# Vertical interpolation as two fp32r products of split operands instead of one fp32 product

### What does this kernel compute?

```python
# layer 0, after the clusters and the mixture
pre_up = gate[:, :, None, None] * x + x              # (8, 256, 64, 64)
up = jnp.repeat(pre_up, 2, axis=1) * w_up[None, :, None, None]
rows = up[:, :, y0, :] * (1 - fy)[:, None] + up[:, :, y1, :] * fy[:, None]   # vertical interpolation
y  = rows[:, :, :, x0] * (1 - fx) + rows[:, :, :, x1] * fx + sx              # horizontal, and the input
# layer 1
y = y + bias
y = sep_upfirdn(y, 2 * up_filter, up=2, down=1)
y = leaky_relu(y, 0.2) * sqrt(2)
y = sep_upfirdn(y, down_filter, up=1, down=2)
```

### What was edited?

The 64 rows are loaded twice, onto both halves of the partitions. ScalarE rounds all of them to fp32r; on the upper half VectorE then subtracts the rounded rows from the rows, which leaves the low parts there. GpSimd splits the weights `lin` (the same 64 rows on both halves) once into a high and a low part. Two fp32r products, with the high and with the low weights, take the place of the fp32 product. The split of block q+2 stands at the sixth pair of block q; those of the first two blocks stand in rounds 4 and 5 of the mixture fit.

```diff
+                low_parts = [sb(f"low_parts{i}", [P, IN_LOWS * WO], F32R) for i in range(2)]
+                lin_h, lin_l = (sb(f"lin_{part}", [P, H], F32R) for part in "hl")
...
                     def load_low(q):
                         if q >= 2:
-                            sp.wait_ge(lin_mm, q - 1)
+                            sp.wait_ge(low_split, q - 1)
...
-                        sp.dma_start(low[q % 2][0:HO], lows[:, at:at + IN_LOWS, :]).then_inc(low_loaded[q % 2], 16)
+                        for half in range(2):
+                            sp.dma_start(low[q % 2][half * HO:(half + 1) * HO], lows[:, at:at + IN_LOWS, :]).then_inc(low_loaded[q % 2], 16)
...
                     for q in range(BLOCKS):
-                        store(2 * q)
                         if q + 2 < BLOCKS:
                             load_low(q + 2)
+                        store(2 * q)
...
-                    for i in range(2):
-
-                        nc.gpsimd.memset(low[i][HO:P], 0.0).then_inc(low_cleared, 1)
-                    pool.wait_ge(low_cleared, 2)
+                    nc.gpsimd.tensor_copy(lin_h[:], const("lin")).then_inc(lin_split, 1)
+                    pool.wait_ge(lin_split, 1)
+                    nc.gpsimd.tensor_tensor(lin_l[:], const("lin"), lin_h[:].bitcast(F32), ALU.subtract).then_inc(lin_split, 1)
...
                     def lin(q):
 
-                        if q < 2:
-                            pe.wait_ge(low_cleared, q + 1)
-                        pe.wait_ge(low_loaded[q % 2], 16 * (q // 2 + 1))
+                        pe.wait_ge(lin_split, 2)
+                        pe.wait_ge(low_split, q + 1)
                         if q >= 1:
                             pe.wait_ge(lin_out, q)
-                        pe.matmul(lin_acc[:], const("lin"), low[q % 2][:].rearrange("p c w -> p (c w)"),
-                                  start=True, stop=True).then_inc(lin_mm, 1)
+                        pe.matmul(lin_acc[:], lin_h[:], low_parts[q % 2][:], start=True, stop=False)
+                        pe.matmul(lin_acc[:], lin_l[:], low_parts[q % 2][:], start=False, stop=True).then_inc(lin_mm, 1)
...
-                        if r == 4:
+                        if r == 5:
                             lin(0)
...
                 def _(act):
+                    def high_low(q):
+                        act.wait_ge(low_loaded[q % 2], 32 * (q // 2 + 1))
+                        if q >= 2:
+                            act.wait_ge(lin_mm, q - 1)
+                        nc.scalar.activation(low_parts[q % 2][:], low[q % 2][:].rearrange("p c w -> p (c w)"), ACT.Copy).then_inc(low_high, 1)
...
-                        if r == 5:
+                        if r in (3, 4):
+                            high_low(r - 3)
+                        if r == 6:
                             lin_copy(0)
...
                         if u >= 2:
                             result(u - 2)
+                        if u % IN_PAIRS == 5 and u // IN_PAIRS + 2 < BLOCKS:
+                            high_low(u // IN_PAIRS + 2)
...
                 def _(v):
...
+                    def split_low(q):
+                        v.wait_ge(low_high, q + 1)
+                        rest = low_parts[q % 2][HO:P]
+                        v.tensor_tensor(rest, low[q % 2][HO:P].rearrange("p c w -> p (c w)"), rest.bitcast(F32), ALU.subtract).then_inc(low_split, 1)
...
                         v.tensor_reduce(sums[:, :, 0:2 * K], prod[:], AX.X, ALU.add).then_inc(summed, 1)
 
+                        if r in (3, 4):
+                            split_low(r - 3)
                         v.wait_ge(total, r + 1)
...
                         if u >= 1:
                             dn1_low(u - 1)
+                        if u % IN_PAIRS == 5 and u // IN_PAIRS + 2 < BLOCKS:
+                            split_low(u // IN_PAIRS + 2)
```

More of the change, by code:

```diff
@@ L795, in mixture_and_resample @@
                 low_loaded = [sem(f"low_loaded{i}") for i in range(2)]
-                low_cleared = sem("low_cleared")
+                lin_split = sem("lin_split")
+                low_high = sem("low_high")
+                low_split = sem("low_split")
                 res_stored = [sem(f"res_stored{i}") for i in range(RESULTS)]
```

### Where does the old version spend its time?

One profiled execution on the slowest core, in us unless ns is written; L12 is line 12 of the kernel. 1 busy time (PEld: TensorE's weight loads), 2 busy tenths in 40 slices (PEclk: granted clock), 3 DMA queues, 4 the chain that ended last, 5 costly groups with the idle time before them and its releaser, 6 DMA issues.

```text
span 1568.8 us, 32013 instructions; the slowest of 8 cores (1563.8 to 1568.8 us)
## 1 busy us (share of the span) xinstructions
PE 1429.6 (91%) x11547; PEld 1232.2 (79%) x11547; DVE 975.8 (62%) x2059; ACT 823.8 (53%) x1683; POOL 618.6 (39%) x967
## 2 busy tenths in 40 slices
PE   3997994109999999999999999999999999999998
PEld 1455432008999999999999999999999999999998
DVE  1224414876666666666666666666666666666675
ACT  0110011105666666666666666666666666666665
POOL 2630000105444444444444444444444444444441
PEclk9997997559999999999999999999999999999999
DMA  9997696001222222222222222222222222222111
GB/s 283 329 332 257 208 342 197 0 0 44 58 58 58 58 58 58 58 61 69 58 58 58 58 58 58 58 58 58 58 61 68 66 67 72 59 58 58 32 28 41
DMA packets 112411, 145.94 MB, mean 93 GB/s; under 512 B 20608, under 2 KB 86144, under 8 KB 104064
## 3 DMA queue, kind: packets, MB, share of 16 engines
q1 hardware_dynamic: 112256, 143.90, 31.0%
HBM read 106.14 MB, written 37.75 MB: 92 GB/s over the span
## 4 chain that ended last, share of the span: by engine, by line
PE 77%; issue 3%; DVE 3%; ACT 0%; POOL 0%; DVEq 0%; POOLq 0%
PE bank L976 29%; PE twin L954 12%; PE bank L986 12%; PE bank L964 11%; PE twin L964 11%; PE bank L924 2%; DVE prod L1131 0%; DVE maha L1118 0%; DVE sums L1135 0%; DVE wdiff L1114 0%; ACT sq L1013 0%; DVE diff L1105 0%; PE bank L941 0%; POOL lift L897 0%; DVE top L1129 0%
## 5 line engine op out<-in xcount | busy, mean ns | idle before, releaser
L976 PE MATMUL bank<-down_t,leaky 128*128 128x128 f32 x4096 | 498.4, 275 | 0.2 <-DVE leaky L1193 0.2
L976 PEld LDWEIGHTS bank<-down_t,leaky 128*128 128x128 f32 x4096 | 478.9, 191 | 0.7 <-DVE leaky L1193 0.4
L904 POOL TENSOR_TENSOR x_l<-x_sum,x_h 128x256 fp32r<-128x256 f32 x256 | 188.0, 734 | 674.2 <-ACT x_h L1034 674.2
L1193 DVE SCALAR_TENSOR_TENSOR leaky<-twin,slope_t 128x512 f32<-128x512 f32 x256 | 177.1, 692 | 344.7 <-ACT slope_t L1047 344.7
L1040 ACT ACTIVATE dn_h<-bank 128x512 fp32r<-128x512 f32 x256 | 153.4, 599 | 304.7 <-PE bank L976 304.7
L1200 DVE TENSOR_TENSOR up_l<-twin,up_h 128x512 fp32r<-128x512 f32 x256 | 177.1, 692 | 36.7 <-ACT up_h L1028 3.7
L1028 ACT ACTIVATE up_h<-twin 128x512 fp32r<-128x512 f32 x256 | 153.2, 598 | 64.4 <-PE twin L954 64.4
L1184 DVE SCALAR_TENSOR_TENSOR x_sum<-lift,coef,img 128x128 f32<-128x128 f32 x512 | 181.8, 395 | 0.0
L1193 DVE SCALAR_TENSOR_TENSOR leaky<-bank,slope_t 128x512 f32<-128x512 f32 x256 | 177.2, 692 | 0.0
L1206 DVE TENSOR_TENSOR dn_l<-bank,dn_h 128x512 fp32r<-128x512 f32 x256 | 174.3, 681 | 1.6 <-ACT dn_h L1040 1.6
L1047 ACT ACTIVATE slope_t<-bank 128x512 f32<-128x512 f32 x256 | 153.4, 599 | 27.1
(11 more groups left out here) (218 smaller groups left out, 2307.6 us busy)
## 6 DMA issues: line engine op xcount, KB each, us to landing
rows<-in_x_first SPq DMA_DIRECT2D x32, 1024.0 KB, 23.3
rows<-in_x_own SPq DMA_DIRECT2D x32, 1024.0 KB, 15.7
out<-res SPq DMA_DIRECT2D x64, 512.0 KB, 3.5
conv_dram<-own_px SPq DMA_DIRECT2D x8, 512.0 KB, 16.7
low<-conv_dram SPq DMA_DIRECT2D x32, 128.0 KB, 4.0
img<-in_x_own SPq DMA_DIRECT2D x32, 0.5 KB, 7.0
cst<-in_consts SPq DMA_DIRECT2D x1, 447.0 KB, 4.8
filter_at<-in_consts SPq DMA_DIRECT2D x1, 256.0 KB, 18.2
```

The costliest lines, as they stand in the source:

```text
L904: nc.gpsimd.tensor_tensor(x_l[u % 3][:], x_sum[u % 3][:], x_h[u % 3][:].bitcast(F32), ALU.subtract).then_inc(x_low, 1)
L976: mm = pe.matmul(d1_acc[u % 2][:, at:at + W], leaky[u % 2][k][:, i, j * P:(j + 1) * P], down_t[:, k, :], start=(k == j == i == 0), stop=(k ...
L1193: v.scalar_tensor_tensor(out=leaky[u % 2][k][:].rearrange("p i h -> p (i h)"), in0=u2_acc[k][:], scalar=GAIN, in1=slope_t[k][:], op0=ALU.m ...
```

### What were the times without the change?

| | before |
|---|---|
| median of 3 runs | 1569.99 us |
| profiled execution, its own time | 1570.98 us |
| span of its slowest core | 1568.8 us (cores 1563.8 to 1568.8) |
| granted TensorE clock, 384 us to the end | 1.00 |
| busy share of the span: PE, DVE, ACT, POOL | 91%, 62%, 53%, 39% |
| PE busy, 0 to 300 us and 300 to 384 us | 213.74 and 35.98 us |
| PE busy, 384 to 1560 us | all of it |
| DVE, ACT, POOL busy, 560 to 1000 us | 301.34, 284.62, 204.55 of 440 us |
| DMA, 560 to 1000 us | 23% busy, 61 GB/s |
| PE waits listed, 450 to 1500 us | none |

### Faster or slower?

The edit hardly moved the run time (+0.34%).

The changed kernel takes 1575.03 us (median of 7 runs) against 1568.3 us (median of 7) for the kernel before; some executions, two of the 7 changed and one of the 7 before among them, lie in a slower state of the chip (one die at a lower clock), and every ratio here leaves them out. The ratio of the two is 1.0034, with a 95% interval of 1.0023 to 1.0045: slower by 5.3 us.

A forecast was written before the change was run, and what follows sets the result against it. The prediction took TensorE, busy without a gap from 384 us on, to set the time; 1570 - 12 (products) + 9 (stalls) + 1 (mixture stage) = 1568 us, expected between 1558 and 1576, with chance 0.98 for within 2%.

The forecast's parts named there:

- 12 us saved: Vertical products on TensorE: two fp32r products in place of one fp32 product save 0.39 us for each of 31, 12 us.
- the sum: Whole kernel: 1570 - 12 + 9 + 1 = 1568 us, no change that counts.
- two of 0.51 us: Vertical fp32 product on TensorE: its cost of 0.84 us was called less than its two records of 0.51 us.
- the subtraction delays up_l by 0.4 to 0.55 us: VectorE between dn_l and up_l: TensorE stands still 0.2 to 0.4 us in each of 30 blocks, 9 us come back.
- the way to slower: Loop over blocks: ScalarE's conversion delays up_h and the subtraction; 0.6 us stall per block, 18 us against 12 saved, 1577 us.
- 1 us on VectorE's serial chain in the mixture stage: Mixture stage: two subtractions, where VectorE waits for a sum over partitions, add about 1 us to its serial chain.

### Why the forecast of a small gain became a small loss

The kernel got slower by 5 us because the new subtraction on VectorE stands where TensorE had 0.12 us to spare: right ahead of `up_l`, the low part of the first upsampling. It makes `up_l` 0.62 us late, and the products of TensorE that wait for it are late by 0.51 us, once in each of 30 blocks of 8 pairs: 15 us. The two fp32r products save 0.37 us in each of 31 blocks, 11 us. Another 1.5 us were lost at the start of the loop, where TensorE's clock rises later. Point by point:

- **Forecast: the fp32 product costs 0.84 us in the loop, two fp32r products cost 0.45 us, 12 us saved.** Right in size. The pair with the vertical product went from 5.44 to 5.07 us, 0.37 us or 11.4 us in all. With the products kept and the rounding and the subtraction left out of the loop (its products then read stale rows) the kernel took 1559 us against 1569.7 us. One reading beside the sum was off: the fp32 product's row of 1.02 us spans two overlapping records of 0.59 us each, not two of 0.51 us; the sum doesn't use it. The Trainium skill, "FP8 and Floating Point Precision", TensorE Precision Notes, says that true FP32 takes four passes through the array; the trace comes near: 0.84 us for the fp32 product of 512 columns is 3.7 times the 0.23 us from one fp32r product of 512 columns to the next.
- **Forecast: the subtraction delays up_l by 0.4 to 0.55 us, with 0.18 us of room, so that TensorE stands still for 0.2 to 0.4 us a block: 9 us.** The mechanism was right and this is the term that was mis-sized: 0.51 us a block, 15 us, which is more than the products save and turns the gain into a loss. Both halves were off the same way. The delay is 0.62 us: up_l starts 1.43 us after `dn_l`, the operation that stood right ahead of it, against 0.82 us in a pair without the subtraction. In VectorE's full stream operations start 0.61 us apart and overlap a little; here the subtraction started 0.71 us after dn_l and up_l 0.72 us after the subtraction, each only when its predecessor had ended. With 0.61 us twice and 0.18 us of room the delay would have been 0.40 us and the stall 0.22 us (an estimate from these intervals), the low end of the forecast; the lost overlap adds 0.21 us. And the room was 0.12 us, which adds 0.06 us: the end of the operand's row and the start of the waiting product lie 0.06 us apart even when the product waits for nothing else.
- **The runs that show that the place was nearly the whole cost.** The kernel before took 1569.7 us beside these runs. With the rounding and the subtraction two pairs later, ahead of the pair in which TensorE has the vertical products to do, the kernel took 1558.7 us, 0.6% less than the kernel before. With only the subtraction moved into a wait of VectorE it took 1560.3 us. With rounding and subtraction in their place but one fp32 product kept, which does not read what they write, it took 1582.7 us, with the same stall. The Trainium skill, "Perfetto Trace Analysis", Optimization Strategies, tells the reader to work on the engine for which TensorE waits; the traces agree, though here that engine is only 64% busy and what helped was its order.
- **Forecast, as the way to slower: ScalarE's rounding makes up_h and the subtraction late, 0.6 us a block.** The size was close, the culprit was another. ScalarE's rounding made `up_h`, the high part of the first upsampling, 0.16 us late, but with the subtraction out of the way only 0.05 us of a block's stall was left, 0.16 less the room of 0.12 us; and the subtraction itself didn't wait for the rounding, which had ended 0.26 us before it started.
- **Forecast: 1 us on VectorE's serial chain in the mixture stage.** Too much: from one sum over partitions to the next, the two rounds with a subtraction take 9.21 us against 9.13 us, 0.08 us each and 0.16 us in all.
- **Not in the sum: the clock at the start of the loop.** The granted clock there is 0.50 (1.2 GHz) and rises to 1.00 (2.4 GHz) 4.1 to 5.7 us into the loop in the kernel before, 6.1 to 8.6 us in the changed one (8 cores each; 4.5 and 7.9 us on core 0). The shorter products leave TensorE a gap of 0.56 us while it is at the lower level. When the two products of that pair were done twice, the gap was gone, the clock rose 4.0 to 5.5 us into the loop and the first block took 37.1 us in place of 38.6 us: these are the 1.5 us. With the split kept and one fp32 product, it also rose early (4.1 to 5.4 us); with the two fp32r products and no split in the loop, late (7.4 to 9.1 us). The Trainium skill, "TensorE: Matmul & The Clock Gate", Part 1, says that the clock follows how busy the array has been recently; by that rule the gap delays the rise, and the traces agree.

In sum the forecast was 12 us saved, 9 and 1 us paid: 2 us shorter. Of the loop, 11.4 us were saved, 15.4 us paid to the stall and about 1.5 us to the clock, which makes 5.5 us longer; it measured 5.8 us longer on the median core.

### What carries over to other kernels?

When an engine fills its time and another feeds it, an operation put on the feeder costs about its length less the room at the very place where it stands, even where the feeder is busy for only 62% of the span, as here; look for the feeder's waits, or for the step in which the full engine has extra work, and put it there. Measure that room as operand end to product start, less the interval that is seen when the product really waits (0.06 us here). A term given with a range should take the full length of the added operation as its upper end: here 0.2 to 0.4 us was written and 0.51 us came, because the added operation also broke the overlap of its neighbours. The runs show this on one loop only.

### What did the runs show of the hardware that was not expected?

- The subtraction over 64 partitions takes 0.69 us on 512 columns, as long as one of the mixture stage over 128 partitions and 512 columns (0.68 us): using half the partitions saved nothing.
- Work can shorten the time while the clock is at its lower level: 0.86 us of repeated products in a gap of 0.56 us made the first block 1.5 us shorter.
- The doubled loads of the low rows, DMA share 24% against 23% from 400 to 700 us on core 4, cost nothing that the pair lengths show: all pairs away from the split and the products stayed at 4.61 us.
- Where no operand is late, VectorE's operations in the loop start before their predecessor's record ends, dn_l by 0.08 us. The subtraction starts 0.03 us after that end, and so does up_l behind the subtraction. A late operand is not the reason: the rounding had ended 0.26 us before the subtraction started, up_h 0.48 us before up_l, and when the subtraction stood in VectorE's wait, its operand had been there for 1.76 us and the 0.03 us was the same. It is the only VectorE operation of the loop that starts at partition 64 and not at 0, which would fit both intervals; a subtraction on the lower half was not tried, so the reason is not shown.
